# TensorE's address work, woven between the down products of the routed experts

### What is the reference?

```python
x = x + tanh(g_xattn[0]) * additive_attention_film(layernorm(x), ctx)     # tanh over 77 text tokens: "the scan"
x = x + tanh(g_ffn[0])   * low_rank_linear(layernorm(x))
x = x + tanh(g_xattn[1]) * cross_attention(layernorm(x), ctx)
x = x + tanh(g_ffn[1])   * moe(layernorm(x))

# moe
topk_idx, tw = _route(x, router_w, bias)
combine = (one_hot(topk_idx, E) * tw[..., None]).sum(1)
h = einsum('td,edf->etf', x, gate_w)
u = einsum('td,edf->etf', x, up_w)
y = einsum('etf,efd->etd', silu(h) * u, down_w)
routed = einsum('etd,te->td', y, combine)
sh = silu(x @ sh_gate_w) * (x @ sh_up_w) @ sh_down_w
return routed + sh
```

### What was edited?

Behind the scan, where the unit three ahead is a routed one too, the load of a pair's word, the cutting out of its two owners and the eight offsets stand in pieces behind single matmuls of that unit's down products (places 0, 2, 3 and 4 of the first half, 6, 7 and 8 in the second). In other slots they stay together where they were. Matmuls, waits and buffers are the same.

```diff
-            def product(out_, terms):
+            def product(out_, terms, step=None):
 
                 for n, (lh, ll, rh, rl) in enumerate(terms):
                     pe.matmul(out_, lh, rh, start=n == 0, stop=False)
+                    if step:
+                        step(3 * n)
                     pe.matmul(out_, lh, rl, start=False, stop=False)
+                    if step:
+                        step(3 * n + 1)
                     last = pe.matmul(out_, ll, rh, start=False, stop=n == len(terms) - 1)
+                    if step:
+                        step(3 * n + 2)
                 return last
...
-            def addresses(v):
+            def word(v):
 
                 if v.pair == 0:
                     pe.wait_ge(ids_ready, v.g + 1)
-                word = pe.value_load(ids[0:1, v.g % 2, v.pair:v.pair + 1])
-                owners[v.n] = [pe.snap((word >> (4 * b)) & 15, min_val=0, max_val=E - 1) for b in range(2)]
-                for e in owners[v.n]:
-                    for c in range(2 * KC):
-                        pe.lower_val((e * (KC * D) + c * P) * 2)
+                words[v.n] = pe.value_load(ids[0:1, v.g % 2, v.pair:v.pair + 1])
+
+            def owner(v, b):
+
+                e = pe.snap((words[v.n] >> (4 * b)) & 15, min_val=0, max_val=E - 1)
+                owners.setdefault(v.n, []).append(e)
+                if b == 1:
+                    words.pop(v.n)
+
+            def offsets(v, b, cs):
+
+                for c in cs:
+                    pe.lower_val((owners[v.n][b] * (KC * D) + c * P) * 2)
+
+            def addresses(v):
+
+                word(v)
+                for b in range(2):
+                    owner(v, b)
+                for b in range(2):
+                    offsets(v, b, range(2 * KC))
+
+            def address_step(v, m):
+
+                if m == 0:
+                    word(v)
+                if m == 2:
+                    owner(v, 0)
+                if m in (3, 4):
+                    offsets(v, 0, (2 * (m - 3), 2 * (m - 3) + 1))
+                if m == 6:
+                    owner(v, 1)
+                if m in (7, 8):
+                    offsets(v, 1, (2 * (m - 7), 2 * (m - 7) + 1))
+
+            def woven(T):
+
+                ahead, done = began(T, -1), began(T, DOWN)
+                return ahead if ahead and ahead.routed and done and done.routed and T >= STEPS * SLOTS else None
...
-            def down_part(v, b):
+            def down_part(v, b, ahead):
+
+                step = (lambda m: address_step(ahead, 6 * b + m)) if ahead else None
...
                                                                          down[:, n % 4, 0, f], down[:, n % 4, 1, f])
-                                                                        for f in range(2)])
+                                                                        for f in range(2)], step)
...
-                        down_part(v, b)
+                        down_part(v, b, woven(T - b))
...
                 v = began(T, -1)
-                if v and v.routed:
+                if v and v.routed and not woven(T):
                     addresses(v)
```

More of the change, by code:

```diff
@@ L919, in setup @@
                     last.then_inc(setup_pe, 1)
-            owners = {}
+            owners, words = {}, {}
             def routed_product(out_, w_hi, w_lo, e, f, v, b):
```

### What does the profiler show before the change?

How to read it: one execution, slowest core, us unless ns; L and a number is a source line. 1 busy time by engine, 2 the same in 40 slices (tenths; PEclk the granted TensorE clock), 3 DMA queues, 4 the chain that set the end, 5 groups by cost and what they waited for, 6 DMA issues and landing times.

```text
span 1582.9 us, 34591 instructions
## 1 busy us (share of the span) xinstructions
PE 1297.5 (82%) x11876; PEld 761.4 (48%) x11876; DVE 951.6 (60%) x2301; ACT 1081.0 (68%) x1781; POOL 528.8 (33%) x505
## 2 busy tenths in 40 slices
PE   5777687787688999998999899889997886898860
PEld 2212242333225554655475546554665575577750
DVE  7997657635743765387538864885467865223323
ACT  4998886777886899878987897768872441222320
POOL 1101121121453221425543444256434434403216
PEclk8868997999799999999999999999998997899995
DMA  7654502503122343364444554434346554679954
GB/s 209 221 194 119 126 1 67 139 1 90 67 84 73 95 121 87 99 169 134 141 114 126 156 148 117 131 101 144 98 133 199 136 134 129 165 190 237 260 169 119
DMA packets 234433, 207.59 MB, mean 131 GB/s; under 512 B 121945, under 2 KB 191137, under 8 KB 234273
## 3 DMA queue, kind: packets, MB, share of 16 engines
q1 hardware_dynamic: 210017, 160.29, 38.1%
q0 software_dynamic: 12288, 33.57, 6.7%
q10 hardware_dynamic: 11968, 11.54, 2.4%
HBM read 110.01 MB, written 70.16 MB: 114 GB/s over the span
## 4 chain that ended last, share of the span: by engine, by line
PE 48%; ACT 21%; DVE 17%; issue 7%; POOL 4%; another core or an unknown queue 2%; DMA 1%; POOLq 0%; SPq 0%; ACTq 0%; DVEq 0%
ACT tanh_tiles L1251 17%; PE psF L1020 8%; PE psE L866 6%; PE psE L868 5%; PE psE L867 5%; PE psY L866 3%; PE psY L868 3%; PE psY L867 3%; PE psF L866 2%; PE psF L872 2%; PE psF L867 2%; PE psF L868 2%; POOL work L852 1%; PE psF L1190 1%
## 5 line engine op out<-in xcount | busy, mean ns | idle before, releaser
L1251 ACT ACTIVATE tanh_tiles<-feat,text_bias 128x512 f32<-128x512 f32 x1232 | 774.6, 714 | 78.2 <-DVE feat L1627 59.6
L1020 PE MATMUL psF<-tanh_tiles,wslide 128*32 128x512 f32 x2464 | 368.5, 654 | 58.1 <-ACT tanh_tiles L1251 57.0
L1656 DVE TENSOR_TENSOR tile<-tile,psE 128x512 f32<-128x512 f32 x128 | 87.5, 684 | 164.0 <-ACT tile L1278 86.1
L823 POOL DMA_INDIRECT xs_rows<-xs,slot_i x128 | 127.9, 999 | 116.8 <-PE psF L1020 45.5
L799 POOL TENSOR_TENSOR hid<-tile,hid 128x512 f16<-128x512 f32 x76 | 88.4, 1164 | 231.9 <-ACT hid L1270 231.0
L1270 ACT CAST hid<-tile 128x512 f16<-128x512 f32 x128 | 78.6, 614 | 124.2 <-DVE tile L1656 105.2
L866 PE MATMUL psY<-down,hid 128*128 128x256 f16 x512 | 142.8, 279 | 18.6 <-issue 12.2
L866 PE MATMUL psE<-xg,up_hi 128*128 128x128 f16 x768 | 148.2, 222 | 10.4 <-issue 9.4
L867 PE MATMUL psE<-xg,up_hi 128*128 128x128 f16 x768 | 148.2, 222 | 5.7 <-issue 5.5
L868 PE MATMUL psE<-xg,up_lo 128*128 128x128 f16 x768 | 147.7, 221 | 6.2 <-issue 6.2
L1278 ACT ACTIVATE tile<-psE 128x512 f32<-128x512 f32 x128 | 75.7, 591 | 112.2 <-remote 59.6
(11 more groups left out here) (311 smaller groups left out, 2844.6 us busy)
## 6 DMA issues: line engine op xcount, KB each, us to landing
down<-down_split SPq DMA_DIRECT2D x208, 256.0 KB
y_rows<-hid SPq DMA_DIRECT2D x52, 256.0 KB
xs_rows<-peakT SPq DMA_DIRECT2D x24, 512.0 KB, 6.7
y_rows<-tanh_tiles ACTq DMA_DIRECT2D x44, 256.0 KB
down_split<-hid SPq DMA_DIRECT2D x18, 256.0 KB, 3.1
xscan<-in_x SPq DMA_DIRECT2D x8, 512.0 KB, 6.0
x<-in_x SPq DMA_DIRECT2D x8, 512.0 KB, 5.1
w_lin<-w_split SPq DMA_DIRECT2D x15, 256.0 KB
```

The costliest lines, as they stand in the source:

```text
L823: pool.indirect_dma_start(xs_dram[g % 2], bass.IndirectOffsetOnAxis(ap=slot_i[:, g % 3, c, k:k + 1], axis=0), xs[:, c // NT, c % NT], None ...
L1020: last = pe.matmul(psF[32 * j:32 * j + 32, RHO, :], wslide[:, c, 31 - g:63 - g], tanh_tiles[:, st.at(SETS, 2 * g + c) % HRING, j], start=g ...
L1251: act.activation(tanh_tiles[:, n % HRING, j], feat[:, c], ACT.Tanh, bias=text_bias[:, c, col:col + 1]).then_inc(h_ready, 1)
L1656: dve.tensor_tensor(tile[:, n], tile[:, n], psE[:, (2 * v.n + 1) % 3], ALU.mult).then_inc(g_done, 1)
```

### How fast was the old version?

| what | value |
|---|---|
| time, median of 3 (lowest to highest) | 1582.98 us (1579.55 to 1585.23) |
| profiled execution: its time, its span | 1584.61 us, 1582.9 us |
| TensorE matmul busy | 1297.5 us, 82% |
| ScalarE, VectorE, GpSimd busy | 1081.0, 951.6, 528.8 us |
| chain that ended last: TensorE, ScalarE, VectorE, issue | 48%, 21%, 17%, 7% |
| TensorE busy from 1380 to 1430, 1430 to 1480, 1480 to 1530 us | 45.52, 41.70, 43.98 us |
| TensorE busy from 1530 to 1583 us | 1.74 us |

### What was expected?

The prediction took TensorE's instruction stream, 5.18 us of work per unit, as the limit behind the scan. Of 11.8 us idle only load latency could go, 33 x 0.07 = 2 us at most: 1581.5 us, range 1574 to 1586.

### What happened to the run time?

The kernel needs nearly the same time, 0.25% more.

| | before | after |
|---|---|---|
| median of 39 runs each | 1582.43 us | 1586.81 us |
| ratio, 95% interval | | 1.0025 (1.0017 to 1.0034) |
| profiled execution, span | 1582.9 us | 1579.5 us |
| from the routing's rank sums (start) to TensorE's last matmul | 215.5 us | 219.4 us |
| from there to the span's end | 50.0 us | 49.9 us |

A forecast was written before the change was run, and what follows sets the result against it.

The forecast's parts named there:

- The idle time ahead of the down products is no gain: Behind the scan, 11.8 us of TensorE waits before a half's first down product: not to be had, the instruction stream being the limit.
- The lead that the stream builds during the down products shrinks by as much as the gap, and gate starves earlier: In woven pairs, closing the 0.31 us gap shrinks the second half's lead equally; the stream keeps 5.18 us of work per unit.
- The prediction's sum: Behind the scan, only some load latency can go, 2 us at most: 1581.5 us foretold.
- the largest chance: Whole kernel's time stays within 0.3%: chance 0.58, against 0.28 for faster and 0.14 for slower.
- A little of the load's latency may hide behind two down products: In the 33 woven pairs, some latency of the word's load is hidden: 33 x 0.07 = 2 us at most.
- The strongest way to slower, one more stall of 0.31 us in each pair: First down half: the word's load stalls the stream once more, 10 us over 33 pairs, 1593 us; slower had chance 0.14.
- The end of TensorE's work sets the end: At the kernel's end, PE's end releases the last gathers, so the saving of at most 2 us would count.
- the stream's costs: Per unit behind the scan: 0.033 us of the instruction stream for a down product, 0.84 us for the address work.

### Why was the prediction right in its mechanism and wrong in its sum?

The kernel became 0.25% slower, 4.4 us, because TensorE's instruction stream (its working through its instructions in order, ahead of the array), and not its array, sets the time of a pair behind the scan, and the change makes that stream longer. A pair is here 12 down, 24 gate and 24 up products with the address work among the down products; without pauses or stretches at half the clock it took 5.49 us instead of 5.32.

- **The idle time ahead of the down products is no gain: right, and shown.** The prediction refused the 11.8 us of idle time ahead of the first down product of a half, since it took the idle for the mark of a stream that is itself the limit. With half the columns in the down products, as many instructions and 0.64 us less array work per unit, the time stayed (ratio 0.999, 0.9974 to 1.0006) and the gap grew. With 16 register additions taken out of the gate products the pair fell from 5.32 to 4.26 us, and 0.6 us of the saving came out in the up products, which were unchanged.
- **The lead that the stream builds during the down products shrinks by as much as the gap, and gate starves earlier: right, as far as the gap goes.** The down part fell from 1.87 to 1.70 us, the gate part rose from 1.49 to 1.83 us, which is the 0.17 us of the gap and as much again from the longer stream. With the load left in place and the rest woven into the second half, the gap within the down products was gone and gate took 1.92 us: the whole pair was no shorter.
With the shift unpacked and nothing woven, a pair took 5.44 us and the kernel 1.0024 of its time (1.0008 to 1.0041). Woven with seven instructions it took 5.40 us and 1.0031 (1.0012 to 1.005). So the added instruction costs about 0.12 us and the cutting about 0.08 us per pair; by the pairs, both together are, within their spread, the 0.17 us of the change. The prediction's sum had a saving of at most 2 us in this place and the kernel got a loss of 4.4 us, just beyond its range (1586.8 against 1586); the ratio of 1.0025 is still of the kind to which it gave the largest chance, within 0.3%.
- **A little of the load's latency may hide behind two down products: not seen.** In the changed kernel the idle time stands behind the first down product (0.38 us in the chain of waits), where the load of the word now is; only one product was queued ahead of it. With the load alone moved there, a pair took 5.39 us, not less than 5.32.
- **The strongest way to slower, one more stall of 0.31 us in each pair:** right in its sign, too large, and not by that stall. The idle time in the down products became shorter (0.55 to 0.36 us); the stream's extra work was paid in the gate products.
- **The end of TensorE's work sets the end: right.** From its last matmul to the end of the span it is 50.0 us before and 49.9 us after.

What stays open is why the same seven instructions take 0.08 us more when they are cut apart: with only the load moved a pair took 5.39 us, with only the others moved 5.46 us (5.42 us without one pair of 5.97). Each is one trace, and the differences are near their spread.

Two of the prediction's readings were off, without bearing on its steps. It solved for the stream's costs from starts on the timeline, but took two of them, 1394.40 and 1399.58 us, from the chain of waits, where the same two down products begin 0.09 us later than on the timeline of the kernel before:

```profile
1394.31 0.27 PE L866 MATMUL psY<-down,hid 128*128 128x256 f16 x1
...
1399.49 0.27 PE L866 MATMUL psY<-down,hid 128*128 128x256 f16 x1
```

By the timeline alone a down product costs the stream 0.026 us and the address work 0.93 us, instead of 0.033 and 0.84; the sum of 5.18 us per unit is the same. And its saving of at most 33 times 0.07 us is 2.3 us, not 2.

The Trainium skill, page "Perfetto Trace Analysis", section "Tensor Engine Instruction (MATMUL, LD_WEIGHTS)", says that the reported window of a matmul begins when the engine starts to read its operands, behind the decoding in the sequencer and the queues. This case agrees: a gate or up product has a row of 0.22 us at a distance of 56 ns from the next as well as at 80 ns, so what the stream spends ahead of a product does not show in the product's row, only in the distance of the starts.

### What carries over to other kernels?

An engine's idle time next to register work is worth closing only if the instruction stream gets ahead somewhere: look whether the products that follow run at the array's pace (56 ns here) to their end, or fall back to the stream's (80 ns here). If they fall back, what helped here was fewer instructions, and the place to take them from is the most frequent one: 16 register additions fewer (with the register addresses that they make) were worth 1.06 us per pair, while moving the seven address instructions gained nothing. Before register work is split up in the source, read in the built program how it is packed; a split can add instructions.

### What had not been expected of the hardware

- A plain register addition among matmuls, with the register address that it makes, costs TensorE's stream at least 0.066 us (5.32 us per pair against 4.26 without 16 of them), while a down product without a register costs it about 0.03 us (an estimate from the rows of the kernel before). Packing pays: the seven address instructions hold 19 register operations and a load and take 0.84 to 0.93 us by the same estimate, where 19 additions at 0.066 us would be 1.25 us without the load.
- The stream may run about 1 us ahead of the array: behind 24 down products, 48 gate and up products ran nearly at the array's pace, 2.90 us (1385.29 to 1388.19 us in the kernel after) instead of 3.96 us.
- Pauses of up to 1.2 us stand among the up products in 8 of the 23 pairs, ahead of products that wait for no one. They are in the same 8 places in all eight kernels, so they belong to the place in the program and not to chance; no run here shows what they are. In the kernel with the gate's additions taken out, five of them were followed by stretches at half the clock (a granted clock of 0.50, 1.2 GHz, as from 1477.90 to 1480.00 us); the kernel before had one such stretch (1424 to 1426 us), the kernel after none. This took back part of what the shorter stream gave.
